# One graph network on one core: where a weighing stands, two added waits on GpSimd, and wider sums

## The chip, the core and the metric

One core of a Trainium2 chip runs the whole program. The metric is the device time in microseconds (us) of one launch. PE is TensorE, PEld its weight load, DVE is VectorE, ACT is ScalarE, POOL is GpSimd, SP is SyncE (here a queue for loads and stores).

## The reference, cut to what matters

There are 12500 nodes of 96 features and 400000 edges sorted by destination. The first layer, which holds everything that the change touches, computes for each edge (h is the normed input):

```
edge_input = concat(h[src], edge_attr)                       # 96 + 32
messages   = gelu(edge_input @ mW1 + mb1) @ mW2 + mb2
gates      = sigmoid(gelu(edge_input @ gW1 + gb1) @ gW2 + gb2)
aggregated = segment_sum(messages * gates, dst)
update     = gelu(concat(h, aggregated) @ uW1 + ub1) @ uW2 + ub2
```

A layer norm follows, and then two graph convolutions in which each node again sums weighted rows of its neighbours, mixes them by a gate and applies a relu.

## The kernel before, in words

**Stages.** A setup and a node stage write `src_table`, which holds `h @ W` for both hidden layers of every node (192 floats a row). The edge stage runs over all edges. An update stage and the two convolutions follow; the change reaches them through the window starts alone.

**The edge stage.** 128 edges are a tile, 4 tiles a quad, 8 tiles a group, and 16 tiles (4 quads, 2 groups) an iteration. There are 196 iterations. The first 4 carry preparations for the convolutions; the other 192 each also build one block set of an adjacency matrix on PE (8 parts, `build_part`), which ACT copies out of PSUM (`keep_part`, L1355) and SP stores. `edge_pass` (L577) gives every engine the same order of iterations; each engine then has its own instruction list, and semaphores alone tie them.

**A quad's way through the engines.** POOL issues four indirect DMAs (L956), each fetching 128 rows of `src_table` into `hid[s]`; `s_gath[s]` counts their landings, 16 for each. PE multiplies the edge attributes (`attr_product`). DVE adds both (`add`, L1656), ACT applies gelu (L1339), DVE takes the gate's dot product (`dot`), ACT a tanh, DVE writes the gate and a one-hot matrix of destinations (`gate`), ACT weighs the hidden rows by the gate (`weigh`, L1352, counted by `s_gated`), and PE sums them by destination into a window of 64 nodes (L1149). There are four `hid` buffers, so quad s of an iteration is gathered only when quad s of the iteration before has been weighed (the wait on `s_gated`, L953). POOL's sequencer takes a wait and hands gathers to the engine ahead of their turn.

**Window sums.** A group's sum stands in its own 64 columns of PSUM. DVE adds it to `acc` at the group's first node (`window_sum`, L1606), a group at a time; PE waits for that (`s_acc`) before it starts the next sum in those columns.

**Loads.** SP loads the source ids of a half iteration (two quads) once both quads that used the same buffer have landed (L702, L703), then the attributes, then starts a store of adjacency blocks (L695).

**Order on ACT.** For quad s: weigh(s), copy of part 2s, tanh(s+1), gelu(s+2), copy of part 2s+1.

Of the kernel before, what the change touches and what calls it, by code (L numbers as in the profile page):

```python
# [26 lines left out]
N = 12500  # L27
# [23 lines left out]
WINDOW_LOG2 = 6  # L51
ACC = NODES + WINDOW
GATE_ROW = D
# [4 lines left out]
WEIGHT_LOADS = 17 + QUAD  # L58
SETUP_STEPS = 21
POOL_CONSTANTS = 12  # L60
# [111 lines left out]
def build(nc, io):  # L172
    ctx = contextlib.ExitStack()
    with ctx:
# [12 lines left out]
        def sb_in(phase, name, shape, dt=F32):  # L187
            return phase.enter_context(nc.sbuf_tensor(name, shape, dt))
# [20 lines left out]
        with contextlib.ExitStack() as edges_phase:  # L209
            rel = sb_in(edges_phase, "rel", [P, TILES])  # L210
            weight = sb_in(edges_phase, "weight", [P, TILES])
            attr = [sb_in(edges_phase, f"attr{b}", [P, 2 * P]) for b in range(GROUPS_PER_ITER)]
            w_attr = sb_in(edges_phase, "w_attr", [P, QUAD * H2])
            lim_g = sb_in(edges_phase, "lim_g", [GB, 8, 4])
            diag = sb_in(edges_phase, "diag", [GB, 5, GB])
            msg_w2_t = sb_in(edges_phase, "msg_w2_t", [D, D + 1])
            upd_bottom = sb_in(edges_phase, "upd_bottom", [D, D])
            iota_z = sb_in(edges_phase, "iota_z", [P, 2 * Z_PAD], F16)
        table_sb = sb("table_sb", [P, BLOCKS * D])

# [147 lines left out]
        iota, gate_w2_now = iota_now[:, :], gate_w2[:, :]  # L368
        sums = [sg[0][:, WINDOW * g:WINDOW * (g + 1)] for g in range(GROUPS_PER_ITER)]
        part_bank = [px, const, sg[1]]  # L370
# [206 lines left out]
        def edge_pass(eng, rounds, iteration, round_end=None, part=None, round_start=None, alone=0, end=None):  # L577

            with eng.Fori(0, rounds) as r:
                n0 = eng.snap(r * ITERS)
                o0 = eng.snap(r * OCTETS)
                w0 = eng.snap(r * OCTET_PAIRS)

                def prepare(c, ahead):
                    done = eng.snap(r * SLICES + c)
                    if part:
                        part(c, done)
                    iteration(c, n0 + c, isinstance(c, int) and c == 0, False, None, ahead)  # L590
                    if end:
                        end(c, done)

                def pair(w, final):
                    for h in range(2):
                        o = eng.snap(w * 2 + h) if not isinstance(w, int) else w * 2 + h
                        last = final and h == 1
                        it = o + BUILD_FROM
                        iteration(it, n0 + it, False, last, (o, eng.snap(o0 + o), h, eng.snap(w0 + w)),
                                  None if last else (o + 1, eng.snap(o0 + o + 1)))  # L600

                if round_start:
                    round_start(r)
                prepare(0, None)
                with eng.Fori(1, SLICES - 1) as c:
                    prepare(c, None)
                prepare(SLICES - 1, (0, o0))
# [42 lines left out]
        def _(sp):  # L650
# [46 lines left out]

            def edges(it, n, first, last, build, ahead):
                for b in range(GROUPS_PER_ITER):
# [204 lines left out]
        def _(pool):  # L904
# [42 lines left out]

            def gather(it, n, first, last, build, ahead):
# [12 lines left out]
            def gather_end(r):  # L961
                wait_apart(pool, s_acc, r * GROUPS + GROUPS)
                gathers_back(pool, s_gath, [gathered(ITERS - 1, QUAD, less) for less in QUAD_SPARED], s_round[0])
# [74 lines left out]
        def _(pe):  # L1038
# [59 lines left out]
            def bank_free(i):  # L1098
# [3 lines left out]
                return max(j for j in range(PARTS) if j % BANKS == i) + 1 - PARTS  # L1102

            def load_places(nb):
                wait_apart(pe, s_pick, nb + 1)
# [24 lines left out]

            def edges(it, n, first, last, build, ahead):
                if build:
# [5 lines left out]
                for s in range(QUADS_PER_ITER):  # L1138
# [6 lines left out]
                    pe.wait_ge(s_gated, QUADS_PER_ITER * n + s + 1)  # L1145
                    if s % 2 == 0 and not (first and s == 0):
                        pe.wait_ge(s_acc, GROUPS_PER_ITER * n + s // 2)
                    for t in range(QUAD):
                        op = nc.tensor.matmul(sums[s // 2][0:ACC_ROWS, :], msg[s % 2][:, t, :],  # L1149
                                              hot[s % 2][:, t, :], start=(s % 2 == 0 and t == 0),  # L1150
                                              stop=(s % 2 == 1 and t == QUAD - 1))
                    op.then_inc(s_seg, 1)
# [3 lines left out]
            def edges_end(r):  # L1156
                pe.wait_ge(s_acc, r * GROUPS + GROUPS)
                pe.wait_ge(s_evac, r * (PARTS * OCTETS) + (PARTS * OCTETS + EVAC_CREDIT))
# [130 lines left out]
        def _(act):  # L1289
# [64 lines left out]

            def keep_part(i, nb, h, w):  # L1355
                q, b = divmod(i, QUAD_PARTS)
                if i == 0:
# [7 lines left out]

            def edges(it, n, first, last, build, ahead):
                if first:
# [29 lines left out]
            def prepared(c, done):  # L1397
# [3 lines left out]
            act.wait_ge(s_rel_out, 32)  # L1401
            edge_pass(act, rounds, edges, lambda r: act.wait_ge(s_acc, r * GROUPS + GROUPS),
                      end=prepared)
# [101 lines left out]
        def _(dve):  # L1505
# [75 lines left out]

            do.did(v.tensor_scalar(top[:, 1:2], top[:, 0:1], 0.0, None, ALU.max))
            do.wait()
# [13 lines left out]
            new_source(CHUNKS - 1, (CHUNKS - 1) % 2)  # L1597

            def add_window(it, n, g, rows, first, s_sum, value, s_done):

                start = dve.value_load(base_i[0:1, bass.ds(it * GROUPS_PER_ITER + g, 1)], min_val=0, max_val=NODES)
                window = acc[0:rows, bass.ds(start, WINDOW)]
                if not first:
                    dve.wait_ge(s_done, GROUPS_PER_ITER * n + g)
                dve.wait_ge(s_sum, value)
                v.tensor_tensor(window, window, sums[g][0:rows, :], ALU.add).then_inc(s_done, 1)  # L1606

# [99 lines left out]

            def window_sum(it, n, g, first):
                add_window(it, n, g, ACC_ROWS, first, s_seg, QUADS_PER_ITER * n + 2 * g + 2, s_acc)

            def edges(it, n, first, last, build, ahead):
                if first:
# [3 lines left out]
                for s in range(QUADS_PER_ITER):  # L1716
                    if s == 2 and ahead:
                        pick_sides(*ahead)
                    gate(it, n, s, not (first and s < 2))
                    if s == 0 and not first:  # L1720
                        window_sum(it - 1, n - 1, 1, False)
                    if s == 2:
                        window_sum(it, n, 0, first)
                    if s < 2 and build:
# [7 lines left out]
                    if s + 2 < QUADS_PER_ITER:  # L1732
                        add(it, n, s + 2)
                    elif not last:
                        add(it + 1, n + 1, s + 2 - QUADS_PER_ITER)
                if last:
                    window_sum(it, n, 1, False)

            def edges_start(r):
                place_windows(Steps(dve, s_shift, r * 3), iota, pass_f[:, bass.ds(r, 1)], None)  # L1740
                wait_apart(dve, s_round[0], r + 1)
# [406 lines left out]
```

## Time and profile before

| what | value |
|---|---|
| median of 3 runs | 8860.19 us (8858.74 to 8863.74) |
| the profiled execution's own time | 8854.84 us |
| its span in the profile | 8852.9 us |
| mean granted TensorE clock | 0.921 |
| busy over the span | PE 83%, POOL 74%, DVE 56%, PEld 54%, ACT 31% |
| gathers of the edge stage (L956) | 3127, 133.5 to 4395.0 us |

The edge stage fills the first half of the span. Busy time of POOL counts its gathers' own durations; the time between one gather and the next is listed as idle, put down to "issue" where nothing in the profile explains it. An engine that is not the bottleneck may be idle at no cost.

### The profile page before, as it was taken

To read this page: it belongs to the slowest core of one execution; us is meant where nothing else is said; L and a number is where in the kernel's file an instruction comes from. 1 tells how busy PE (TensorE), PEld (TensorE's weight loads), DVE (VectorE), ACT (ScalarE), POOL (GpSimd) and SP (SyncE) were. 2 spreads that over 40 slices of the span, in tenths; PEclk is the share of its full clock that TensorE was granted. 3 is DMA by queue.
4 is the path that set the end of the run, shared out by engine and by line. 5 is a ranking of instruction groups with operands and counts; after the bars stand their busy time and mean duration, and the time that the engine had idled before them with its cause. 6 is when DMAs were issued, how large, how long until landed. Compare 5 with 4: busy or idle time off the path is not lost.

```text
span 8852.9 us, 151063 instructions
## 1 busy us (share of the span) xinstructions
PE 7385.9 (83%) x42144; PEld 4759.0 (54%) x42144; DVE 4935.6 (56%) x11836; ACT 2727.5 (31%) x6600; POOL 6519.3 (74%) x6424
## 2 busy tenths in 40 slices
PE   5788888888888888888877888888885888888886
PEld 4566666666666666666643444444444444444443
DVE  6888888888888888888771222222213222222223
ACT  3565665556565666565530000000000000000000
POOL 3677777777777777777657777777775777777774
PEclk8899999999999999999968999999996999999997
DMA  5465655656565666565546777777765777777776
GB/s 164 141 181 176 181 179 179 181 175 181 177 181 176 182 180 179 180 182 176 176 147 203 247 245 253 244 247 245 249 236 184 244 246 252 242 251 253 239 253 207
DMA packets 936184, 1818.04 MB, mean 205 GB/s; under 512 B 280495, under 2 KB 748736, under 8 KB 878448
## 3 DMA queue, kind: packets, MB, share of 16 engines
q10 hardware_dynamic: 65600, 773.65, 23.5%
q1 hardware_dynamic: 618592, 578.41, 20.6%
q0 software_dynamic: 251856, 464.10, 19.9%
q8 instruction: 93, 1.52, 0.1%
q14 instruction: 43, 0.35, 0.0%
HBM read 1361.12 MB, written 454.48 MB: 205 GB/s over the span
## 4 chain that ended last, share of the span: by engine, by line
POOL 41%; issue 22%; DMA 14%; DVE 9%; PE 8%; ACT 3%; DVEq 1%; POOLq 1%; SPq 0%; ACTq 0%
POOL hid L1001 14%; POOL feat_in L1001 11%; POOL hid L956 11%; DMA hid<-src_table,src_ids 8%; POOL rows_more L1001 5%; DVE hid L1656 3%; DVE one_hot_src L1703 2%; PE pa L1093 2%; ACT msg L1352 2%; DMA hid<-in_src 1%; DMA rows_more<-conv_table,hid 1%; PE bd L1126 1%; DVE one_hot_dst L1702 1%; DVE prod L1665 1%; ACT blocks L1361 1%
## 5 line engine op out<-in xcount | busy, mean ns | idle before, releaser
L956 POOL DMA_INDIRECT hid<-src_table,src_ids x3127 | 3248.6, 1039 | 1020.1 <-issue 840.7
L1234 PE MATMUL bd<-ring,table_sb 128*96 128x480 f32 x6272 | 2717.6, 589 | 17.6 <-issue 17.6
L1001 POOL DMA_INDIRECT hid<-conv_table,hid x1596 | 1548.2, 970 | 512.0 <-issue 491.6
L1234 PEld LDWEIGHTS bd<-ring,table_sb 128*96 128x96 f32 x6272 | 1042.2, 171 | 1444.7 <-issue 1444.7
L1944 DVE TENSOR_TENSOR conv_hot<-iota_now,hid 128x512 f32<-128x512 f32 x134 | 92.9, 694 | 2632.0 <-DMA hid<-in_weight 2594.1
L1001 POOL DMA_INDIRECT feat_in<-conv_table,hid x1056 | 1040.7, 985 | 321.9 <-issue 321.0
L1093 PE MATMUL pa<-w_attr,attr 128*128 128x384 f32 x1568 | 698.5, 573 | 560.8 <-DVE hid L1656 541.0
L1126 PE MATMUL bd<-one_hot_dst,one_hot_src 128*128 128x168 bf16 (+1 forms) x10368 | 1112.0, 260 | 0.0
L1339 ACT ACTIVATE hid<-hid 128x768 f32<-128x768 f32 x784 | 660.0, 842 | 879.0 <-DVE hid L1656 839.3
L1126 PEld LDWEIGHTS bd<-one_hot_dst,one_hot_src 128*128 128x128 bf16 x10368 | 930.1, 104 | 0.8
L1703 DVE SCALAR_TENSOR_TENSOR one_hot_src<-iota_lo,side_now 128x384 bf16<-128x384 bf16 x1536 | 930.2, 606 | 0.0
L1352 ACT ACTIVATE msg<-hid,msg 128x96 f32<-128x96 f32 x3136 | 909.2, 363 | 46.1 <-DVE msg L1680 46.1
L1361 ACT ACTIVATE blocks<-bd 128x480 f32<-128x480 f32 (+1 forms) x1152 | 658.7, 572 | 404.9 <-PE bd L1126 396.7
L1459 ACT ACTIVATE buf_b<-pa,mix_b_half 96x448 f32<-96x448 f32 x56 | 35.3, 630 | 2419.4 <-PE pa L1243 2419.4
L1149 PE MATMUL sg<-hot,msg 128*98 128x64 f32 x6272 | 673.7, 251 | 59.5 <-ACT msg L1352 59.5
L1093 PEld LDWEIGHTS pa<-w_attr,attr 128*128 128x128 f32 x1568 | 291.3, 206 | 774.9 <-DVE hid L1656 632.8
L1149 PEld LDWEIGHTS sg<-hot,msg 128*98 128x98 f32 x6272 | 631.4, 172 | 71.9 <-DVE acc L1606 47.3
L1093 PE MATMUL pb<-w_attr,attr 128*128 128x384 f32 x1568 | 599.1, 505 | 27.9 <-DVE hid L1656 27.8
L1001 POOL DMA_INDIRECT rows_more<-conv_table,hid x528 | 498.1, 943 | 161.0 <-issue 160.0
L1656 DVE TENSOR_TENSOR hid<-pa,hid 128x768 f32<-128x768 f32 x392 | 373.6, 953 | 400.4 <-DMA hid<-src_table,src_ids 400.0
L1702 DVE TENSOR_SCALAR one_hot_dst<-iota_z,side_now 128x688 bf16<-128x688 f16 x1152 | 517.5, 449 | 0.0
L1473 ACT ACTIVATE hid<-bd,side_flag 96x480 f32<-96x480 f32 x32 | 21.0, 657 | 1601.7 <-PE bd L1234 1601.7
(248 smaller groups left out, 9204.3 us busy)
## 6 DMA issues: line engine op xcount, KB each, us to landing
ring<-adjacency ACTq DMA_DIRECT2D x448, 1680.0 KB
adjacency<-blocks SPq DMA_DIRECT2D x384, 980.0 KB
attr<-in_attr SPq DMA_DIRECT2D x392, 128.0 KB
hid<-src_table,src_ids POOLq DMA_INDIRECT x3127
hid<-conv_table,hid POOLq DMA_INDIRECT x1596
feat_in<-conv_table,hid POOLq DMA_INDIRECT x1056
conv_table<-table_sb SPq DMA_DIRECT2D x28, 336.0 KB, 2.4
feat_half<-feat_keep SPq DMA_DIRECT2D x56, 168.0 KB
```

Source lines behind the costliest of these rows:

```text
L956: pool.indirect_dma_start(out=hid[s][:, t, :], out_offset=None, in_=src_rows, in_offset=bass.IndirectOffsetOnAxis(ap=src_ids[s // 2][:, j: ...
L1001: pool.indirect_dma_start(out=conv_g[j][slot][:, t, :], out_offset=None, in_=conv_rows[l], in_offset=bass.IndirectOffsetOnAxis(ap=conv_ids ...
L1093: last = nc.tensor.matmul(attr_ps[s % 2][:, 512 * h:512 * h + 2 * H2], attr[s // 2][:, P * (s % 2):P * (s % 2 + 1)], w_attr[:, 2 * H2 * h: ...
L1126: op = nc.tensor.matmul(out[:, :, bass.ds(places[q][t], FAN)], y_s[q][t][:, k, :], z_s[q][t][:, z0:z0 + FAN * m].rearrange("p (b d) -> p b ...
L1149: op = nc.tensor.matmul(sums[s // 2][0:ACC_ROWS, :], msg[s % 2][:, t, :], hot[s % 2][:, t, :], start=(s % 2 == 0 and t == 0), stop=(s % 2 ...
L1234: op = nc.tensor.matmul(side_ps[w].rearrange("r (o z) -> r o z", o=UNIT_OCTETS), table_sb[:, D * k:D * (k + 1)], ring[slot][:, :, OCTET_FA ...
L1339: nc.scalar.activation(flat, flat, ACT.Gelu).then_inc(s_gelu, 1)
L1352: op = nc.scalar.activation(m[:, t, 0:D], hid[s][:, t, 0:D], ACT.Copy, scale=m[:, t, GATE_ROW:GATE_ROW + 1])
L1361: nc.scalar.activation(blocks[h][:, first:first + m, WIDTH * q:WIDTH * (q + 1)], part_bank[i % BANKS][:, 0:WIDTH * m].rearrange("p (b w) - ...
L1656: v.tensor_tensor(pair, attr_ps[s % 2][:, :].rearrange("p (b c) -> p b c", b=2)[:, :, 0:2 * H2], pair, ALU.add).then_inc(s_added, 1)
L1702: v.tensor_scalar(z_s[q][t][:, :], iota_z[:, :], place, None, ALU.is_equal)
L1703: v.scalar_tensor_tensor(out=y_s[q][t][:, :, :], in0=iota_lo[:, :].unsqueeze(1).to_broadcast([P, 3, P]), scalar=side_now[:, 0, QUAD * q + ...
```

## The change

POOL's list of an iteration gets two waits: ahead of quad 0, for the landing of quad 3 of the iteration before; ahead of quad 2, for the landing of quad 1 of the same iteration. ACT's copy of part 2s+1 moves behind the next quad's weighing. The sums of four groups (two iterations) are collected in one strip of 160 PSUM columns, zeroed by one matmul; each group's matmuls write 64 of these columns at an offset that PE reads from a table, and DVE adds the strip once in two iterations. Seven steps on DVE at the start work out the strips' starts and offsets; windows whose offset would be over 96 are moved. Three of the loops are written out for their first iterations.

```diff
             def gather(it, n, first, last, build, ahead, half, span):
                 for s in range(QUADS_PER_ITER):
                     if s % 2 == 0:
                         wait_apart(pool, s_ids[s // 2], 16 * n + 16)
+                    if s == 0 and not first:
+                        wait_apart(pool, s_gath[QUADS_PER_ITER - 1],
+                                   gathered(it - 1, QUAD, QUAD_SPARED[QUADS_PER_ITER - 1]))
+                    if s == 2:
+                        wait_apart(pool, s_gath[1], gathered(it, QUAD, QUAD_SPARED[1]))
                     if not first:
                         wait_apart(pool, s_gated, QUADS_PER_ITER * (n - 1) + s + 1)
...
+            def load_offsets(it):
+                _, offsets = nc.values_load_multi_w_load_instructions(
+                    offset_i[0:1, bass.ds(it * GROUPS_PER_ITER, GROUPS_PER_ITER)], engines=[mybir.EngineType.PE], ...)
+                return offsets
...  # PE, edges
+                offset = load_offsets(it)
...
-                    if s % 2 == 0 and not (first and s == 0):
-                        pe.wait_ge(s_acc, GROUPS_PER_ITER * n + s // 2)
+                    if half == 0 and s == 0:
+                        if not first:
+                            pe.wait_ge(s_acc, span)
+                        nc.tensor.matmul(sums, zero[:, :].to_broadcast([P, ACC_ROWS]), first_base[:, 0:SPAN], start=True, stop=False)
                     for t in range(QUAD):
-                        op = nc.tensor.matmul(sums[s // 2][0:ACC_ROWS, :], msg[s % 2][:, t, :],
-                                              hot[s % 2][:, t, :], start=(s % 2 == 0 and t == 0), ...)
+                        op = nc.tensor.matmul(sg[0][0:ACC_ROWS, bass.ds(offset[s // 2], WINDOW)], msg[s % 2][:, t, :],
+                                              hot[s % 2][:, t, :], start=False, ...)
...  # ACT, edges
                 for s in range(QUADS_PER_ITER):
                     weigh(n, s)
                     if build:
+                        if s > 0 or not (isinstance(build[0], int) and build[0] == 0):
+                            keep_part(2 * s - 1, *build[1:])
                         keep_part(2 * s, *build[1:])
...
-                    if build:
-                        keep_part(2 * s + 1, *build[1:])
+                if last:
+                    keep_part(PARTS - 1, *build[1:])
...  # DVE, setup (four of the seven new steps)
+            do.did(v.tensor_reduce(span_base[:, :], first_base[:, :].rearrange("p (s g) -> p s g", g=SPAN_GROUPS),
+                                   AX.X, ALU.min))
+            do.did(v.tensor_tensor(in_spans[0], in_spans[1], by_span, ALU.subtract))
+            do.did(v.tensor_scalar(offset_i[:, :], base_f[0:1, :], float(LAST_OFFSET), None, ALU.min))
+            do.did(v.tensor_tensor(first_base[:, :], first_base[:, :], base_f[:, :], ALU.subtract))
...  # DVE, edges
+            def span_sum(it, n, span):
+                start = dve.value_load(span_i[0:1, bass.ds(it // SPAN_ITERS, 1)], min_val=0, max_val=N)
+                total = acc[0:ACC_ROWS, bass.ds(start, SPAN)]
+                after(dve, s_acc, span)
+                dve.wait_ge(s_seg, QUADS_PER_ITER * (n + SPAN_ITERS))
+                v.tensor_tensor(total, total, sums, ALU.add).then_inc(s_acc, 1)
...
                     gate(it, n, s, not (first and s < 2))
-                    if s == 0 and not first:
-                        window_sum(it - 1, n - 1, 1, False)
-                    if s == 2:
-                        window_sum(it, n, 0, first)
...
                         add(it, n, s + 2)
                     elif not last:
                         add(it + 1, n + 1, s + 2 - QUADS_PER_ITER)
+                    if s == 0 and half == 0 and not first:
+                        span_sum(it - SPAN_ITERS, n - SPAN_ITERS, span - 1)
```

## Rows read from the trace of the kernel before

**Rows 1.** Page, part 4: chain that ended last, by engine, share of the span.
```profile
POOL 41%; issue 22%; DMA 14%; DVE 9%; PE 8%; ACT 3%; DVEq 1%; POOLq 1%; SPq 0%; ACTq 0%
```
**Rows 2.** Busy time of each engine in two stretches of the edge stage.
```profile
core 0: us, PE busy (x) PEld busy (x) DVE busy (x) ACT busy (x) POOL busy (x), PEclk, DMA share, GB/s
200.00:400.00 200.00, 137.35 (x917) 100.68 (x916) 160.09 (x395) 91.17 (x231) 133.00 (x131) 0.84 0.44 126
...
1000.00:1600.00 600.00, 521.30 (x4032) 401.65 (x4031) 510.64 (x1260) 360.63 (x895) 463.64 (x448) 0.96 0.60 180
```
**Rows 3.** Lines, POOL, 280 to 4370 us: busy, mean ns | idle.
```profile
L956 POOL DMA_INDIRECT hid<-src_table,src_ids x3043 | 3163.7, 1040 | 927.9 <-issue 817.9 <-ACT msg L1352 108.5 <-DMA src_ids<-in_src 1.5
```
**Rows 4.** Waits, 1000 to 4000 us: total us, times, longest us.
```profile
POOL hid L956 <- issue: 598.5, 1964, 0.4
...
POOL hid L956 <- ACT msg L1352: 82.0, 269, 0.3
```
**Rows 5.** Chain of waits, 2000 to 2440 us: start, duration, what.
```profile
2000.33 2.76 DMA hid<-src_table,src_ids
2003.34 1.59 DMA src_ids<-in_src
...
2070.30 4.33 DMA hid<-src_table,src_ids
...
2193.68 2.77 DMA hid<-src_table,src_ids
2196.71 1.64 DMA src_ids<-in_src
...
2241.43 5.46 DMA hid<-src_table,src_ids
...
2386.27 2.64 DMA hid<-src_table,src_ids
2389.16 1.60 DMA src_ids<-in_src
```
**Rows 6.** Chain of waits, 150 to 260 us: a load of ids.
```profile
194.09 3.34 DMA src_ids<-in_src
```
**Rows 7.** Timeline of POOL, 140 to 260 us: first gathers of two iterations.
```profile
162.96 1.05 POOL L956 DMA_INDIRECT hid<-src_table,src_ids  x1 [19.79 <-ACT msg L1352]
...
198.42 0.94 POOL L956 DMA_INDIRECT hid<-src_table,src_ids  x1 [14.57 <-DMA src_ids<-in_src]
```
**Rows 8.** Timeline of ACT, 158 to 168 us: the weighing ahead of 162.96.
```profile
160.98 1.17 ACT L1352 ACTIVATE msg<-hid,msg 128x96 f32<-128x96 f32 x4 [0.24 <-DVE msg L1680]
```
**Rows 9.** Line L956: durations in ns, min/median/max.
```profile
L956 POOL DMA_INDIRECT hid<-src_table,src_ids x3127: 942/947/1836, 133.5 to 4395.0; - x196
```
**Rows 10.** Groups by line, POOL, 198 to 218.7 us and 233.6 to 254.05 us.
```profile
L956 POOL DMA_INDIRECT hid<-src_table,src_ids x16 | 15.8, 988 | 19.1 <-DMA src_ids<-in_src 14.6 <-issue 4.6
L956 POOL DMA_INDIRECT hid<-src_table,src_ids x16 | 15.9, 991 | 19.5 <-DMA src_ids<-in_src 14.9 <-issue 4.6
```
**Rows 11.** Groups by line and shape, 2000 to 2440 us.
```profile
L1093 PE MATMUL pa<-w_attr,attr 128*128 128x384 f32 x165 | 71.4, 559 | 58.7 <-DVE hid L1656 58.6
...
L1149 PE MATMUL sg<-hot,msg 128*98 128x64 f32 x656 | 70.0, 250 | 0.0
...
L1656 DVE TENSOR_TENSOR hid<-pa,hid 128x768 f32<-128x768 f32 x42 | 40.1, 954 | 45.2 <-DMA hid<-src_table,src_ids 45.2
L1361 ACT ACTIVATE blocks<-bd 128x480 f32<-128x480 f32 x62 | 35.4, 571 | 40.2 <-PE bd L1126 39.0 <-issue 1.2
...
L1606 DVE TENSOR_TENSOR acc<-acc,sg 98x64 f32 x41 | 8.9, 218 | 11.7 <-issue 8.5 <-PE sg L1149 1.6
```
**Rows 12.** Line L1106, 2000 to 2440 us: PE's load of six offsets, ns.
```profile
L1106 PEldq TENSOR_LOAD <-side_off x21: 813/817/827, 2003.8 to 2434.2; - x21
```
**Rows 13.** Timeline of DVE and chain of waits, both in 0:200 us.
```profile
31.89 0.56 DVE L1579 COPY first_base<-sg 128x392 f32<-128x392 f32 x1
...
51.21 4.80 DMA x_c<-in_x
```

More of the change, by code:

```diff
@@ L51 @@
 WINDOW_LOG2 = 6
-ACC = NODES + WINDOW
+SPAN_ITERS = 2
+SPANS = ITERS // SPAN_ITERS
+SPAN_GROUPS = GROUPS // SPANS
+LAST_OFFSET = 96
+SPAN = LAST_OFFSET + WINDOW
+ACC = N + SPAN
 GATE_ROW = D
@@ L368, in build @@
         iota, gate_w2_now = iota_now[:, :], gate_w2[:, :]
-        sums = [sg[0][:, WINDOW * g:WINDOW * (g + 1)] for g in range(GROUPS_PER_ITER)]
+        sums = sg[0][0:ACC_ROWS, 0:SPAN]
         part_bank = [px, const, sg[1]]
@@ L589, in prepare @@
                         part(c, done)
-                    iteration(c, n0 + c, isinstance(c, int) and c == 0, False, None, ahead)
+                    iteration(c, n0 + c, c == 0, False, None, ahead, c % SPAN_ITERS, s0 + c // SPAN_ITERS)
                     if end:
@@ L599, in pair @@
                         iteration(it, n0 + it, False, last, (o, eng.snap(o0 + o), h, eng.snap(w0 + w)),
-                                  None if last else (o + 1, eng.snap(o0 + o + 1)))
+                                  None if last else (o + 1, eng.snap(o0 + o + 1)), h,
+                                  eng.snap(s0 + w + BUILD_FROM // SPAN_ITERS))
                 if round_start:
                     round_start(r)
[L604 to L607, printed above, removed]
+                for c in range(SLICES):
+                    prepare(c, (0, o0) if c == SLICES - 1 else None)
                 for w in range(alone):
@@ L696, in store_blocks, with edges @@
                              kept[:, i, :, :]).then_inc(s_block_out[h], 16)
-            def edges(it, n, first, last, build, ahead):
+            def edges(it, n, first, last, build, ahead, half, span):
                 for b in range(GROUPS_PER_ITER):
@@ L946, in _, with gather @@
                 pool.wait_ge(s_table_out[p], 16 * (CHUNKS // 2))
-            def gather(it, n, first, last, build, ahead):
+            def gather(it, n, first, last, build, ahead, half, span):
                 for s in range(QUADS_PER_ITER):
@@ L1102, in bank_free @@
                 return max(j for j in range(PARTS) if j % BANKS == i) + 1 - PARTS
+            def load_offsets(it):
+                _, offsets = nc.values_load_multi_w_load_instructions(
+                    offset_i[0:1, bass.ds(it * GROUPS_PER_ITER, GROUPS_PER_ITER)], engines=[mybir.EngineType.PE],
+                    min_val=0, max_val=LAST_OFFSET, skip_runtime_bounds_check_because="DVE has bounded them")
+                return offsets
             def load_places(nb):
@@ L1129, in build_part, with edges @@
                 op.then_inc(s_built, 1)
-            def edges(it, n, first, last, build, ahead):
+            def edges(it, n, first, last, build, ahead, half, span):
+                offset = load_offsets(it)
                 if build:
@@ L1355, in keep_part @@
             def keep_part(i, nb, h, w):
+                if i < 0:
+                    i, nb, h = i + PARTS, nb - 1, 1 - h
                 q, b = divmod(i, QUAD_PARTS)
@@ L1364, in keep_part, with edges @@
                     ACT.Copy).then_inc(s_evac, 1)
-            def edges(it, n, first, last, build, ahead):
+            def edges(it, n, first, last, build, ahead, half, span):
                 if first:
@@ L1401, in _ @@
             act.wait_ge(s_rel_out, 32)
-            edge_pass(act, rounds, edges, lambda r: act.wait_ge(s_acc, r * GROUPS + GROUPS),
+            edge_pass(act, rounds, edges, alone=1, round_end=lambda r: act.wait_ge(s_acc, r * SPANS + SPANS),
                       end=prepared)
@@ L1597, in _ @@
             new_source(CHUNKS - 1, (CHUNKS - 1) % 2)
[L1599 to L1606, printed above, removed]
             def place_windows(do, slots, shift, flag):
@@ L1706, in spread_sides, with edges @@
                                            op0=ALU.is_equal, op1=ALU.mult).then_inc(s_yz, 1)
-            def window_sum(it, n, g, first):
-                add_window(it, n, g, ACC_ROWS, first, s_seg, QUADS_PER_ITER * n + 2 * g + 2, s_acc)
-            def edges(it, n, first, last, build, ahead):
+            def span_sum(it, n, span):
[4 more added lines that the diff above has]
+                v.tensor_tensor(total, total, sums, ALU.add).then_inc(s_acc, 1)
+            def edges(it, n, first, last, build, ahead, half, span):
                 if first:
```

38 lines of the change are left out of this document (30 added, 8 removed).

## The prediction, made before the change was run

> **What bounds the kernel now.** I read the chain of waits first: 41% of the span is POOL and 22% is "issue" [rows 1], so the question is what POOL does between its instructions. The windows by stage come next. In 600 us of steady edge stage POOL is listed busy for 463.64 us in 448 gathers, PE for 521.30 and DVE for 510.64 [rows 2]; by that table PE looks like the bound. The groups by line correct it: from 280 to 4370 us the 3043 gathers took 3163.7 us, and the idle time ahead of them sums to 927.9 [rows 3]. Together that is 4091.6 us of a stretch of 4090, so POOL is always either in a gather or in the 927.9/3043 = 0.305 us between two. The waits say that this 0.3 us is no wait: over 3000 us no gap put down to "issue" was longer than 0.4 us, and none put down to the weighing longer than 0.3 [rows 4]. So POOL issues gathers end to end: 1.040 + 0.305 = 1.345 us each, 16 to an iteration, 21.5 us. The other engines wait for it; DVE's wait ahead of `add` is for a gather's landing [rows 11].
>
> **The added waits on POOL.** After the 8 gathers of two quads, POOL now waits until the last of them has landed. A gather's landing comes well after its instruction ends, and until now POOL was by then two gathers further on. Three gathers that end a pair of quads can be told in the chain, because SP's load of ids, which needs both quads landed, stands right behind them: they landed 2.76, 2.77 and 2.64 us after they started [rows 5], mean 2.72. Gathers with no such load behind them took 4.33 and 5.46 us [rows 5]; these are not the ones that the new waits ask for.
>
> When POOL has run dry, the next gather isn't immediate either. The ids landed at 194.09 + 3.34 = 197.43 us [rows 6] and the gather behind them started at 198.42 [rows 7]: 0.99 us. A weighing ended at 160.98 + 1.17 = 162.15 [rows 8] and its gather started at 162.96 [rows 7]: 0.81. The wait on landings stands ahead of the one on `s_gated`, as the one on ids does, so I take 0.99. From the start of the last gather of a pair to the start of the next one it is then 2.72 + 0.99 = 3.71 us in place of 1.345: 2.365 us more at each wait. Queued behind it in POOL's list are all later gathers, and every other engine waits for those.
>
> There are 195 + 196 = 391 such waits. In iterations 1 to 4 POOL stood dry ahead of its first gather anyway (19.79 and 14.57 us in the two shown [rows 7]), so four waits are free there, and the five ahead of quad 2 in iterations 0 to 4 I count free too, since DVE's preparation of side edges follows. 382 x 2.365 = +903 us. From below: landing 2.64, restart 0.81, so 2.105 each, +804. From above: a landing of 5.46 each time, 5.105 each, +1950. I take 2.72 because those rows are the gathers in question.
>
> The Trainium skill (DMA: Bandwidth & Descriptors, "Anatomy of one DMA — SWDGE (gpsimd) path") fits one such DMA at 2.0 us and its bytes over 436e3 per us. For 128 rows of 768 bytes that is an estimate of 2.23 us, where the trace has 2.72; by it the waits would cost 382 x (2.23 + 0.99 - 1.345) = 716 us.
>
> **The length of a gather.** Its median is 0.947 us and its minimum 0.942 [rows 9], its mean 1.040 [rows 3]; in two early iterations, where DVE did other work, 0.988 and 0.991 [rows 10]. So 16 x 0.093 = 1.49 us an iteration come on top of the floor. In steady state DVE is busy 510.64/600 = 85% of the time. With iterations near 26 us the same work makes 70%, and gathers meet it that much less: 1.49 x (1 - 0.70/0.85) = 0.26 us less, in 191 iterations -50 us. Bounds: nothing, or all of it, 1.49 x 191 = -285.
>
> **The wider sums.** DVE gives up four adds of 0.218 us [rows 11] in two iterations for one of 160 columns, by the nearest row (0.218 for 64) an estimate of 0.35. DVE isn't the bound, so 0; were it the bound, (4 x 0.218 - 0.35)/2 = 0.26 us an iteration, -50 us. PE gets a zeroing matmul in two iterations, between 0.250 (64 columns) and 0.559 us (384) [rows 11], and a load of two offsets in each; six offsets take 0.817 [rows 12], which bounds it from above. PE needs 521.30/28 = 18.6 us an iteration (448 gathers are 28 iterations), so 19.7 at most, against 26. One order is worse than before: DVE adds the strip only behind `add` of quad 2, which waits for that quad to land. PE's first sum of every second iteration, and the builds and attribute products queued behind it, stand until then: a quad's gathers (4 x 1.345), the pause (2.365), the add and the strip, some 9 us in two iterations. 2 x 19.7 + 9 = 48.4 us of 52: it fits, and POOL's pauses are the cover. Where the cover is gone, each us that PE lacks in an iteration costs 191. Value 0, range 0 to +170 (the rival below).
>
> **The weighing ahead of the copy.** A copy takes 0.571 us, and ACT waits for PE ahead of many of them [rows 11]; this now stands behind the weighing. What the weighing releases is POOL's next gather of that quad, and POOL never waited for it [rows 4]. With pauses it waits less still. Behind the moved copy stand tanh, gelu and PE's part 2s+2; 0 for all of it, hidden by POOL.
>
> **The setup.** Seven more steps on DVE, five of 392 columns like the copy of 0.56 us [rows 13] and two of a few elements: under 3.5 us. The node stage behind it is held by loads of x a little later (4.80 us at 51.21 [rows 13]), so I count 1. The loops that are written out I count at nothing.
>
> **Sum.** The profiled execution took 8854.84 us: + 903 - 50 + 1 = 9709. The median of the three runs lies 5 us above that execution, so I say 9710 for a median too, which leaves the 5 us in the range.
>
> **Rivals.**
> *Landings come late.* SP starts a store of blocks just behind each pair, and if it now meets the gathers that end a pair, every second wait sees 4.33 us [rows 5] and not 2.72: 191 x 1.61 = +308, 10017 us. For it: the slow rows exist. Against: in the three rows of pairs the store was in the same place.
> *Gathers fall to their floor.* If the pauses take up all that DVE does to gathers, the whole 285 us come back: 9709 - 235 = 9474. For it: the mean does follow DVE's load [rows 10]. Against: DVE works on through the gathers, since it has quads in hand. The Trainium skill (SBUF — State Buffer, "SBUF: two separate sides") has GpSimd locked out of writing descriptors while certain DVE instructions hold a shared port; the trace's 1.040 against 0.947 agrees with a stall of that kind, and by that rule a gather in a pause-free neighbourhood of DVE is at 0.947.
> *PE becomes the bound.* In 200 to 400 us, where PE was less busy, its granted clock was 0.84, against 0.96 in steady state [rows 2]. PE at that level needs 18.6 x 0.96/0.84 = 21.3 us, with the load, the zeroing and the 4.5 us of standing 26.9: 0.9 us over the forecast's iteration, +170, 9880. Against: two of these terms are upper bounds.
> *The waits cost nothing: not slower.* POOL's sequencer runs ahead of its engine, and it is held by the weighing of the quad it wants to refill. If that weighing ended later than the landing of the pair just gathered, the new wait would find its count reached. Then gathers go on at 1.345 us, and the time is the old one less DVE's spared adds meeting fewer gathers: 8850. It decides from the point where a quad's way from gather to weighing is as long as a whole iteration. Against: then POOL would have waited for the weighing before, and it didn't [rows 4].
>
> **How the numbers follow.** Forecast 0.78, late landings 0.07, floor 0.06, PE 0.04, not slower 0.05. The range: from 9480, just over the floor case, to 9960, which takes in PE's case and part of the late landings (0.65 us more at each wait). About 0.2% is what a measurement of this kernel can tell from no change. All cases but the last are slower by over 5%; of the last I give 0.02 to faster, 0.03 to the same.
>
> **What would show it.** Right: POOL's gaps ahead of the first gathers of quads 0 and 2 near 2.6 us, put down to a gather's landing, some 380 of them; other gaps still 0.305; iterations near 26 us; a last gather near 5245 us in place of 4395.0 [rows 9]; the stages after it as long as before; PE busy a smaller share. Wrong: gaps of 0.3 us only; gathers with a mean below 0.97; PE's waits for `acc` filling the stage; an edge stage as long as before.

## The result, and the profile after

The changed kernel takes 9702.34 us (median of 8 runs, 9697.5 to 9712.51), the kernel before 8862.24 on the same chip (median of 8, 8851.43 to 8866.57): a ratio of 1.095, 95% interval 1.0938 to 1.0961. The forecast was 9710, slower.

Busy time of each engine and the chain's shares by engine, on the page of the kernel after:

```profile
span 9688.6 us, 150247 instructions
...
PE 7689.6 (79%) x42340; PEld 4999.3 (52%) x42341; DVE 4898.1 (51%) x11551; ACT 2704.8 (28%) x6600; POOL 6406.0 (66%) x6424
...
POOL 47%; issue 25%; DMA 15%; PE 6%; DVE 3%; ACT 1%; POOLq 1%; DVEq 0%; SPq 0%; ACTq 0%
```

POOL and "issue" take more of the chain than in [rows 1], though every engine is busy a smaller share. Where POOL's time went is in one row of part 5 of each page (count | busy us, mean ns | idle us before). Before:

```profile
L956 POOL DMA_INDIRECT hid<-src_table,src_ids x3127 | 3248.6, 1039 | 1020.1 <-issue 840.7
```

After:

```profile
L970 POOL DMA_INDIRECT hid<-src_table,src_ids x3127 | 3135.8, 1003 | 1968.2 <-issue 890.6
```

The same 3127 gathers have 948.1 us more idle time ahead of them and are busy for 112.8 us less: 835.3 us. The span grew from 8852.9 to 9688.6, by 835.7. So the whole loss stands in this one row, and what is left to explain is those two differences.

Waits of POOL, 1000 to 4000 us, after (total us, times, longest us):

```profile
POOL hid L970 <- issue: 524.4, 1620, 2.1
POOL hid L970 <- DMA hid<-src_table,src_ids: 469.7, 176, 3.3
POOL hid L970 <- ACT msg L1375: 149.1, 57, 2.7
```

In [rows 4] no gap was over 0.4 us. Now 176 + 57 = 233 are long, with a mean of (469.7 + 149.1)/233 = 2.66 us; 3000 us hold 116 iterations of 25.87 us, so two to an iteration. POOL's timeline shows their places (start, duration; in brackets the idle time ahead):

```profile
2003.47 0.94 POOL L970 DMA_INDIRECT hid<-src_table,src_ids  x1 [2.63 <-DMA hid<-src_table,src_ids]
2004.72 0.94 POOL L970 DMA_INDIRECT hid<-src_table,src_ids  x1 [0.30 <-issue]
...
2012.21 0.95 POOL L970 DMA_INDIRECT hid<-src_table,src_ids  x1 [0.30 <-issue]
2015.74 1.49 POOL L970 DMA_INDIRECT hid<-src_table,src_ids  x1 [2.58 <-ACT msg L1375]
...
2029.28 0.94 POOL L970 DMA_INDIRECT hid<-src_table,src_ids  x1 [2.70 <-ACT msg L1375]
...
2042.23 0.94 POOL L970 DMA_INDIRECT hid<-src_table,src_ids  x1 [2.62 <-DMA hid<-src_table,src_ids]
2045.25 1.07 POOL L970 DMA_INDIRECT hid<-src_table,src_ids  x1 [2.07 <-issue]
```

Eight gathers 0.30 us apart, then a pause. Those named after ACT's weighing are the same pauses: POOL looks at `s_gated` right behind the landing wait, and the view names the one of the two whose count moved last. The weighing that POOL needs had ended at least 2.3 us before each pause began. The 2.07 us ahead of the second gather after a pause is a gap of another kind: there are 28, one every 104 gathers (24 of 2.07 us, four of 1.6 to 1.9), and none in the kernel before.

The chain of waits, 2000 to 2440 us, after (start, duration):

```profile
2038.67 2.61 DMA hid<-src_table,src_ids
...
2078.81 2.65 DMA hid<-src_table,src_ids
```

The first landed at 2041.28; the next gather starts at 2042.23, 0.95 us later. These are the two parts of a pause.

Windows, 1000 to 1600 us, after (columns as in [rows 2]):

```profile
1000.00:1600.00 600.00, 465.81 (x3340) 359.94 (x3339) 416.28 (x1003) 294.91 (x740) 370.59 (x369) 0.87 0.49 148
```

369 gathers where [rows 2] have 448; every other engine fell with them, and TensorE's granted clock from 0.96 to 0.87 (a mean over two levels, 1.2 and 2.4 GHz) while PE was busy 78% of the stretch instead of 87%.

### The profile page after: what moved, and what is told of

It reads as the page before. It is cut to its first block, busy times and chain, and to the rows that moved or that the text cites. A ratio compares the mean times of both kernels' runs of the same rounds, so it can differ in the third digit from the quotient of the medians.

```text
span 9688.6 us, 150247 instructions
## 1 busy us (share of the span) xinstructions
PE 7689.6 (79%) x42340; PEld 4999.3 (52%) x42341; DVE 4898.1 (51%) x11551; ACT 2704.8 (28%) x6600; POOL 6406.0 (66%) x6424
## 4 chain that ended last, share of the span: by engine, by line
POOL 47%; issue 25%; DMA 15%; PE 6%; DVE 3%; ACT 1%; POOLq 1%; DVEq 0%; SPq 0%; ACTq 0%
POOL hid L970 19%; POOL hid L1015 12%; DMA hid<-src_table,src_ids 11%; POOL feat_in L1015 11%; POOL rows_more L1015 5%; DMA hid<-in_src 2%; DMA rows_more<-conv_table,hid 1%; PE bd L1146 1%; PE sg L1172 1%; POOLq L570 1%; ACT msg L1375 1%; PE pa L1107 1%; DVE hid L1691 1%; DMA out_nodes<-s_c 0%; DMA hid<-conv_table,hid 0%
## 5 line engine op out<-in xcount | busy, mean ns | idle before, releaser
L970 POOL DMA_INDIRECT hid<-src_table,src_ids x3127 | 3135.8, 1003 | 1968.2 <-issue 890.6
L1146 PE MATMUL bd<-one_hot_dst,one_hot_src 128*128 128x168 bf16 (+1 forms) x10368 | 1169.9, 269 | 0.0
L1107 PE MATMUL pa<-w_attr,attr 128*128 128x384 f32 x1568 | 768.4, 623 | 393.8 <-DVE hid L1691 377.8
L1146 PEld LDWEIGHTS bd<-one_hot_dst,one_hot_src 128*128 128x128 bf16 x10368 | 978.7, 108 | 8.7
L1172 PE MATMUL sg<-hot,msg 128*98 128x64 f32 x6272 | 741.3, 268 | 38.5 <-ACT msg L1375 38.5
L1172 PEld LDWEIGHTS sg<-hot,msg 128*98 128x98 f32 x6272 | 716.1, 190 | 47.2 <-issue 34.0
L1107 PEld LDWEIGHTS pa<-w_attr,attr 128*128 128x128 f32 x1568 | 338.4, 239 | 599.7 <-DVE hid L1691 429.4
L1170 PE MATMUL sg<-first_base,zero 128*98 128x160 f32 x196 | 83.5, 530 | 650.1 <-DVE acc L1749 641.3
L1737 DVE TENSOR_SCALAR one_hot_dst<-iota_z,side_now 128x688 bf16<-128x688 f16 x1152 | 491.3, 427 | 0.0
```

The costliest lines, as they stand in the source:

```text
L970: pool.indirect_dma_start(out=hid[s][:, t, :], out_offset=None, in_=src_rows, in_offset=bass.IndirectOffsetOnAxis(ap=src_ids[s // 2][:, j: ...
L1107: last = nc.tensor.matmul(attr_ps[s % 2][:, 512 * h:512 * h + 2 * H2], attr[s // 2][:, P * (s % 2):P * (s % 2 + 1)], w_attr[:, 2 * H2 * h: ...
L1146: op = nc.tensor.matmul(out[:, :, bass.ds(places[q][t], FAN)], y_s[q][t][:, k, :], z_s[q][t][:, z0:z0 + FAN * m].rearrange("p (b d) -> p b ...
L1172: op = nc.tensor.matmul(sg[0][0:ACC_ROWS, bass.ds(offset[s // 2], WINDOW)], msg[s % 2][:, t, :], hot[s % 2][:, t, :], start=False, stop=(h ...
L1737: v.tensor_scalar(z_s[q][t][:, :], iota_z[:, :], place, None, ALU.is_equal)
```

## The experiments

Theory: the loss is POOL's two drains per iteration, each priced landing + restart less what would else be queued. Rivals: the wider sums or the moved copy carry part of it; the waiting instruction itself costs; landings come late because of SP's stores.

**1. The change without POOL's two waits**

```
-                    if s == 0 and not first:
-                        wait_apart(pool, s_gath[QUADS_PER_ITER - 1],
-                                   gathered(it - 1, QUAD, QUAD_SPARED[QUADS_PER_ITER - 1]))
-                    if s == 2:
-                        wait_apart(pool, s_gath[1], gathered(it, QUAD, QUAD_SPARED[1]))
```

> The changed kernel without its two landing waits on POOL; the wider sums and the moved copy stay. Theory (the pauses behind each pair of quads are the whole loss): all of POOL's gaps are back at 0.305 us and the time is that of the kernel before, 8850 to 8870 us. Rival (PE's first sum of two iterations, which stands behind DVE's strip, delays the weighing past POOL's need, which was met 2.6 to 5 us ahead before): POOL waits for the weighing, each us of an iteration costs 191, so 8900 to 9050. Rival (the wider sums carry the loss): 9700.

Measured: 8864.03 us, ratio 1.0004 (0.9994 to 1.0014). POOL's lines, 280 to 4370 us:

```profile
L965 POOL DMA_INDIRECT hid<-src_table,src_ids x3039 | 3164.1, 1041 | 926.9 <-issue 901.7 <-ACT msg L1370 23.0 <-DMA src_ids<-in_src 2.1
```

This is [rows 3] again to within 2 us. Wider sums, zeroing matmul, strip add, offset loads and the moved copy together neither help nor hurt, to within 0.15%, while POOL issues end to end.

**2. The kernel before with the two waits alone**

```
+                    if s == 0 and not first:
+                        wait_apart(pool, s_gath[QUADS_PER_ITER - 1],
+                                   gathered(it - 1, QUAD, QUAD_SPARED[QUADS_PER_ITER - 1]))
+                    if s == 2:
+                        wait_apart(pool, s_gath[1], gathered(it, QUAD, QUAD_SPARED[1]))
```

> The kernel before with the two landing waits on POOL and nothing else. Theory: two pauses of 2.66 us an iteration, 9690 to 9720 us. Rival (the sums or the moved copy carry part of it): under 9600. If the sums and the copy helped the changed kernel under the pauses, this one is slower than 9702.

Measured: 9675.5 us, ratio 1.0921 (1.0903 to 1.0939). POOL's lines, 280 to 5200 us:

```profile
L961 POOL DMA_INDIRECT hid<-src_table,src_ids x3055 | 3054.9, 1000 | 1866.0 <-DMA hid<-src_table,src_ids 985.7 <-issue 819.5 <-ACT msg L1357 60.8
```

The waits alone give the loss. This kernel is 27 us below the changed one, so the sums and the copy didn't help under the pauses. Its pauses are 2.63 and 2.61 us where the changed kernel has 2.67 and 2.65, which over 382 pauses is 16 of the 27, and its gathers are 0.002 us shorter, another 7. The runs don't overlap (9670 to 9686 against 9697 to 9712), but the intervals of the two ratios touch (1.0939 and 1.0938), so whether the rest of the change costs a little once POOL pauses stays open.

**3. The waits ask for three of the quad's four gathers**

The fourth gather of a quad gets a semaphore of its own, so that POOL restarts while that one is under way. The waits of SP and DVE for a whole quad are split to match (not shown).

```
-                        ).then_inc(s_gath[s], 16)
+                        ).then_inc(s_tail[s] if t == QUAD - 1 else s_gath[s], 16)
...
-                                   gathered(it - 1, QUAD, QUAD_SPARED[QUADS_PER_ITER - 1]))
-                    if s == 2:
-                        wait_apart(pool, s_gath[1], gathered(it, QUAD, QUAD_SPARED[1]))
+                                   gathered(it - 1, QUAD - 1, QUAD_SPARED[QUADS_PER_ITER - 1]))
+                    if s == 2 and not first:
+                        wait_apart(pool, s_gath[1], gathered(it, QUAD - 1, QUAD_SPARED[1]))
...
```

> The changed kernel with the fourth gather of each quad on a semaphore of its own, so that POOL's two waits ask for the first three gathers of a quad only, and one gather is still in flight when they pass. Theory (the price is landing + restart less what is still queued): the next gather starts 2.72 + 0.97 = 3.69 us after the start of the third, and 2.38 after that of the fourth, in place of 1.31: 1.07 more at each of 382 waits, +409, about 9250. Rival (a wait on POOL costs by itself, whatever it asks for): 9700.

Measured: 9342.84 us, ratio 1.0538 (1.0521 to 1.0556), 93 above what the theory gave. POOL's timeline, 2000 to 2034 us:

```profile
2003.91 1.20 POOL L974 DMA_INDIRECT hid<-src_table,src_ids  x1 [0.30 <-issue]
2005.41 0.95 POOL L974 DMA_INDIRECT hid<-src_table,src_ids  x1 [0.30 <-issue]
2010.06 0.94 POOL L974 DMA_INDIRECT hid<-src_table,src_ids  x1 [3.70 <-DMA hid<-src_table,src_ids]
...
2022.48 0.94 POOL L974 DMA_INDIRECT hid<-src_table,src_ids  x1 [1.27 <-DMA hid<-src_table,src_ids]
...
2033.82 1.15 POOL L974 DMA_INDIRECT hid<-src_table,src_ids  x1 [1.64 <-DMA hid<-src_table,src_ids]
```

SP's timeline, same kernel:

```profile
2004.32 0.41 SPq L705 DMA_DIRECT2D adjacency<-blocks  x1
```

Ahead of quad 2 the mean gap over the stage is 1.26 us, near the theory's 1.375. Ahead of quad 0 it is 2.24, and it goes by where SP's store of 980 KB starts. In 49 of the 191 gaps the store starts between 0.5 us ahead of the awaited third gather and 0.4 us behind that gather's start, as at 2004.32 for the gather at 2003.91: those gaps are 3.2 us and more, with a median of 3.5. In 30 gaps the store is 1.2 to 1.5 us ahead, and the median is 2.8. In the other 112 no store is so near, and the median is 1.5. Late landings, the prediction's first rival, are real in this kernel; they aren't in the changed one.

**4. The same waits, for the quad before**

```
-                        wait_apart(pool, s_gath[QUADS_PER_ITER - 1],
-                                   gathered(it - 1, QUAD, QUAD_SPARED[QUADS_PER_ITER - 1]))
+                        wait_apart(pool, s_gath[QUADS_PER_ITER - 2],
+                                   gathered(it - 1, QUAD, QUAD_SPARED[QUADS_PER_ITER - 2]))
...
-                        wait_apart(pool, s_gath[1], gathered(it, QUAD, QUAD_SPARED[1]))
+                        wait_apart(pool, s_gath[0], gathered(it, QUAD, QUAD_SPARED[0]))
```

> The changed kernel with the same two waits, but each asks for the landing of the quad before (quad 0 ahead of quad 2, quad 2 ahead of the next quad 0). Theory: that landing plus the restart, 4.28 + 0.97 = 5.25 us at the slow end, is met about when the four gathers in between are done (4 x 1.31 = 5.2), so no pause: 8850 to 8900. Rival (a wait on POOL costs by itself): 2 x 0.25 us an iteration, 95 us, if it is what a gather is longer by at a quad's start; 9700 if it is the drain of the sequencer.

Measured: 8866.87 us, ratio 1.0004 (0.9994 to 1.0013). POOL's waits, 1000 to 4000 us:

```profile
POOL hid L970 <- issue: 639.7, 2083, 1.3
POOL hid L970 <- DMA hid<-src_table,src_ids: 32.6, 107, 0.3
```

The waiting instruction costs nothing that shows: the gaps put down to a landing are the usual 0.3 us. What costs is that the count is reached only once POOL's list has run dry.

**5. The kernel before without DVE's product for `one_hot_src`**

```
...
+                    if not (isinstance(o, int) and o == 0):
+                        op.then_inc(s_yz, 1)
+                        continue
...
```

> The kernel before, in which DVE writes the one-hot products of the sources (the 0.606 us instruction with two SBUF inputs, eight in an iteration) for the first block set only; later ones reuse them, so the adjacency is wrong. It asks what lengthens a gather beyond 0.947 us. Theory (DVE's instructions do, this one by about a quarter of its own time): the mean falls from 1.040 to about 0.97, the iteration by 1.2 us, the time to about 8640. Rival (the gathers are long for reasons of their queue): mean still 1.04, 8860.

Measured: 8737.39 us, ratio 0.9857 (0.9841 to 0.9874); 8640 was expected. POOL's lines, 280 to 4250 us:

```profile
L956 POOL DMA_INDIRECT hid<-src_table,src_ids x3041 | 3043.7, 1001 | 926.8 <-issue 840.2 <-ACT msg L1352 78.6 <-DMA src_ids<-in_src 7.9
```

Without that instruction a gather's mean falls from 1.040 to 1.001 us, with the gaps unchanged. That is 0.04 of the 0.093 us above the floor; the expectation had 0.97.

**6. A wait behind every quad**

```
-                    if s == 2:
-                        wait_apart(pool, s_gath[1], gathered(it, QUAD, QUAD_SPARED[1]))
+                    if s > 0:
+                        wait_apart(pool, s_gath[s - 1], gathered(it, QUAD, QUAD_SPARED[s - 1]))
```

> The changed kernel with a landing wait behind every quad in place of every second. Theory (each wait costs 2.35 us of pause and 0.13 us at the gather behind it, and gives back some length of gathers): iteration 30.6 us, about 10590. Rival (landings of quads 0 and 2 are late, 4.3 us, since the store of blocks runs then): two of the four waits cost 1.6 us more, about 11200. Rival (a second wait in a half iteration is partly hidden): under 10300.

Measured: 10902.94 us, ratio 1.23 (1.2279 to 1.232), between the two expectations. POOL's timeline:

```profile
2011.49 0.94 POOL L970 DMA_INDIRECT hid<-src_table,src_ids  x1 [2.65 <-DMA hid<-src_table,src_ids]
...
2019.18 0.94 POOL L970 DMA_INDIRECT hid<-src_table,src_ids  x1 [2.65 <-DMA hid<-src_table,src_ids]
...
2026.81 0.94 POOL L970 DMA_INDIRECT hid<-src_table,src_ids  x1 [2.62 <-DMA hid<-src_table,src_ids]
...
2030.87 0.95 POOL L970 DMA_INDIRECT hid<-src_table,src_ids  x1 [0.30 <-issue]
2035.74 0.94 POOL L970 DMA_INDIRECT hid<-src_table,src_ids  x1 [3.93 <-DMA hid<-src_table,src_ids]
```

The landing of the gather at 2030.87 in the chain of waits, and SP's timeline:

```profile
2030.87 3.92 DMA hid<-src_table,src_ids
```

```profile
2011.75 0.41 SPq L704 DMA_DIRECT2D adjacency<-blocks  x1
...
2029.58 0.41 SPq L704 DMA_DIRECT2D adjacency<-blocks  x1
```

Three pauses of an iteration are as long as in the changed kernel; ahead of quad 3 the mean is 3.87 (3.89 from the sixth iteration on). There the awaited gather starts at 2030.87, 1.3 us behind a store. The store at 2011.75 lies 3.8 us ahead of the next awaited gather (2015.59) and does no harm: 2.65. Over the stage the gap's median is 3.96 us with a store 1.2 to 1.4 us ahead of the awaited gather (174 times), 2.73 with one 2 to 3 us ahead, and 2.65 at 3.5 to 4 us.

**7. The same product in three short instructions, in the kernel before**

```
-                    v.scalar_tensor_tensor(out=y_s[q][t][:, :, :], in0=iota_lo[:, :].unsqueeze(1).to_broadcast([P, 3, P]),
-                                           scalar=side_now[:, 0, QUAD * q + t:QUAD * q + t + 1],
-                                           in1=side_now[:, 1:4, QUAD * q + t].unsqueeze(2).to_broadcast([P, 3, P]),
-                                           op0=ALU.is_equal, op1=ALU.mult).then_inc(s_yz, 1)
+                    at = QUAD * q + t
+                    for k in range(3):
+                        op = v.tensor_scalar(y_s[q][t][:, k, :], iota_lo[:, :], side_now[:, 0, at:at + 1],
+                                             side_now[:, 1 + k, at:at + 1], ALU.is_equal, ALU.mult)
+                    op.then_inc(s_yz, 1)
```

> The kernel before, with the one-hot product of a source made by three instructions that compare 128 columns with one scalar and multiply by another (one SBUF input each, some 0.17 us by the 0.449 us of 688 columns) in place of one of 0.606 us with two SBUF inputs. Theory (the second SBUF input is what stalls GpSimd): gathers shorten to 0.97 to 1.0 us, 8640 to 8750, faster than both kernels. Rival (short fast instructions stall GpSimd as much): 8850 to 8950.

Measured: 8776.18 us, ratio 0.9901 (0.9884 to 0.9917), faster than both kernels. POOL's lines, 280 to 4290 us, then DVE's, 1000 to 1600 us:

```profile
L956 POOL DMA_INDIRECT hid<-src_table,src_ids x3044 | 3084.0, 1013 | 927.6 <-issue 867.9 <-ACT msg L1352 56.1 <-DMA src_ids<-in_src 3.7
...
L1705 DVE TENSOR_SCALAR one_hot_src<-iota_lo,side_now 128x128 bf16<-128x128 bf16 x684 | 180.6, 330 | 0.0
```

The kernel before, DVE's lines of the same 600 us:

```profile
L1703 DVE SCALAR_TENSOR_TENSOR one_hot_src<-iota_lo,side_now 128x384 bf16<-128x384 bf16 x224 | 135.6, 606 | 0.0
```

DVE spends 3 x 0.330 = 0.99 us in place of 0.606 for each product, and yet a gather's mean falls from 1.040 to 1.013: DVE's busy time alone doesn't set how long a gather gets; which instruction DVE uses counts. The Trainium skill (SBUF — State Buffer, "Who interferes with whom") has a DVE instruction with two SBUF inputs contend with a GpSimd instruction that reads SBUF, and one with a single input, outside certain fast modes, not. The runs agree in direction: by the edit, the long instruction reads two tiles, each short one a single tile and two scalars. They don't isolate that reason: a short instruction is also another operation and half as long, no run here shows that a gather, which takes its ids from SBUF, counts as one that reads it, and 1.013 with three instructions is still above the 1.001 with none.

**8. Only the wait ahead of quad 2**

```
-                    if s == 0 and not first:
-                        wait_apart(pool, s_gath[QUADS_PER_ITER - 1],
-                                   gathered(it - 1, QUAD, QUAD_SPARED[QUADS_PER_ITER - 1]))
```

> The changed kernel with the wait ahead of quad 2 only. Theory (the waits add up singly): half of the loss, about 9280. Rival (as in the run with one gather in flight, another period shifts the store of blocks onto the gathers waited for, and half of the landings take 4 to 5 us): about 9450.

Measured: 9291.89 us, ratio 1.0485 (1.0463 to 1.0506). POOL's waits, 1000 to 4000 us:

```profile
POOL hid L967 <- DMA hid<-src_table,src_ids: 295.5, 112, 2.8
```

Half of the waits give half of the loss (432 of 840 us, each against its own runs of the kernel before), at 295.5/112 = 2.64 us each. A pause keeps its price when the other is gone.

**9. The sums and the moved copy, without waits, with the product in short instructions**

The edits of experiments 1 and 7 together.

> The changed kernel without landing waits, and with the one-hot product of a source in three instructions: the two parts that speak for a faster kernel. Theory (POOL is the bound; DVE's work counts by how much it lengthens gathers): the wider sums take 0.26 us of two-input work from DVE in an iteration, some 15 us less than the product alone did, 8760. Rival (PE's first sum of two iterations stands behind DVE's strip, and DVE is now busier, so the weighing comes later than POOL needs it): 8800 to 8900.

Measured: 8748.95 us, ratio 0.9873 (0.9857 to 0.989), the fastest of the versions that still build the adjacency; its interval meets that of experiment 7, so the sums' own share isn't shown. POOL's lines, 280 to 4260 us, and its waits, 1000 to 4000 us:

```profile
L965 POOL DMA_INDIRECT hid<-src_table,src_ids x3044 | 3046.7, 1001 | 934.7 <-issue 849.0 <-ACT msg L1370 72.9 <-DMA src_ids<-in_src 12.8
...
POOL hid L965 <- ACT msg L1370: 57.7, 172, 1.3
```

POOL now has waits for the weighing of up to 1.3 us, where [rows 4] have 0.3: the next bound is near.

**10. Experiment 6 with both stores of blocks issued together**

```
-                            store_blocks(o - 2, nb - 2, h, b)
+                            for i in range(2 if b == 0 else 0):
+                                store_blocks(o - 2, nb - 2, h, i)
```

> The kernel with a wait behind every quad, with both stores of blocks started behind quads 2 and 3 (in the first half of the next iteration) in place of one in each half. Theory (a store in flight makes a landing late): the gap ahead of quad 3 falls from 3.87 to about 2.65 us, and those ahead of quads 1 or 2 rise over 3.5. Rival (quad 2 lands late for another reason, such as its ids or attributes): the gap ahead of quad 3 stays at 3.87.

Measured: 11357.28 us (one run). POOL's timeline:

```profile
2223.89 0.94 POOL L971 DMA_INDIRECT hid<-src_table,src_ids  x1 [2.67 <-DMA hid<-src_table,src_ids]
...
2227.95 0.95 POOL L971 DMA_INDIRECT hid<-src_table,src_ids  x1 [0.30 <-issue]
2235.14 0.94 POOL L971 DMA_INDIRECT hid<-src_table,src_ids  x1 [6.25 <-DMA hid<-src_table,src_ids]
```

Its landing in the chain of waits, and SP's timeline:

```profile
2227.95 6.24 DMA hid<-src_table,src_ids
```

```profile
2226.66 1.02 SPq L704 DMA_DIRECT2D adjacency<-blocks  x2
```

The expectation named the wrong quad: SP's part for the first pair runs one iteration behind POOL, so both stores fall on quad 2 and the gap ahead of quad 3 grows instead of vanishing, from 3.89 to a mean of 6.33; the others stay at 2.64 to 2.69. The lateness grew with the number of stores, in this one run. That it goes with where a store starts is shown by the gaps sorted by that distance in experiments 3 and 6, not by this edit, which left the stores on the same gather.

## Why the prediction was right

**The bound.** POOL issues end to end, and a wait on it reaches the end. Shown: the row of POOL accounts for 835.3 of 835.7 us, experiments 1 and 2 put the loss on the waits, and experiment 8 puts half of it on one of them.

**The pauses.** Forecast 382 x 2.365 = 903. From the sixth iteration on, the timeline gives 191 gaps of 2.673 us ahead of quad 0 and 191 of 2.652 ahead of quad 2, where others have 0.305: 191 x 2.368 + 191 x 2.347 = 901. The rows of pairs in [rows 5], not the longer rows between them, were the right price; the chain after shows 2.61 and 2.65 for a landing. The Trainium skill's fit (DMA: Bandwidth & Descriptors, "Anatomy of one DMA — SWDGE (gpsimd) path"), an estimate of 2.23 us here, stayed too low.

One part of this was luck. The three rows of pairs all end quad 1, so they price the wait ahead of quad 2; the prediction had no row for the wait ahead of quad 0. SP's timeline before, 1990 to 2250 us, shows what set these rows apart from the rows of 4.33 and 5.46 us:

```profile
1993.43 0.41 SPq L695 DMA_DIRECT2D adjacency<-blocks  x1
...
2069.28 0.41 SPq L695 DMA_DIRECT2D adjacency<-blocks  x1
...
2241.85 0.41 SPq L695 DMA_DIRECT2D adjacency<-blocks  x1
```

The pair's gather at 2000.33 starts 6.9 us behind a store. The gathers of those two rows, at 2070.30 and 2241.43, end quad 2 and start 1.0 us behind one and 0.4 us ahead of one. The wait ahead of quad 0 came out at the same price because the changed kernel's stores stay clear of its gathers too, which the prediction didn't work out.

**The gathers' length.** This step failed in size. Forecast -50 us (1.040 to 1.024), measured 1.002: 191 x 16 x 0.038 = -116. DVE's share did fall as forecast, from 85% to 416.28/600 = 69%, but its work and the lengthening aren't proportional, as experiments 5 and 7 show. The product is issued as often per iteration after as before, and experiment 2, without the wider sums, has gathers as short (1.000). The timelines of POOL and DVE, laid over each other from the sixth iteration on, show where the change sits. Before, 1363 of 3056 gathers overlap a `one_hot_src` product and take 1.140 us in the mean, the others 0.959. After, 950 overlap one and take 1.100, the others 0.958. So fewer gathers meet the product and each meeting lengthens them less; together that is 0.037 of the 0.038 us. Of the product's time, 82% fell into a gather before and 52% after: part of it now falls into the pauses. That isn't the whole cause, since in experiment 2 it is still 72% (1252 gathers, 1.073 us); why a meeting then costs less stays open. A long gather also meets more by its length, so this places the change and doesn't price the product.

**What was missing.** The 28 gaps right behind restarts, 2.02 us in the mean: 28 x 1.72 = +48. They are in experiment 2 as well (28, of 2.07), so they show with the pauses; what holds POOL there no view shows. The sum of the three terms is 901 + 48 - 116 = 833, near the row's 835.3. The two misses of +48 and -66 nearly cancel. That is luck, and it is why 9710 is within 8 us of the median (9702.34), and the sum of 9709 within 19 of the profiled execution (9690.52).

**Sums and copy at 0.** Shown for a POOL that issues end to end (experiment 1). Under the pauses some 27 us, 0.3%, stay open (experiment 2). PE's standing for the strip did stay covered: the weighings that POOL needs ahead of its pauses came at least 2.3 us early. Waits of all engines and groups by shape, after, 1000 to 4000 and 2000 to 2440 us:

```profile
PE sg L1170 <- DVE acc L1749: 380.6, 58, 7.8
...
L1170 PE MATMUL sg<-first_base,zero 128*98 128x160 f32 x18 | 7.7, 530 | 61.2 <-DVE acc L1749 61.2
...
L1749 DVE TENSOR_TENSOR acc<-acc,sg 98x160 f32 x9 | 2.9, 322 | 1.4 <-issue 0.5
```

The new zeroing takes 0.530 us (bounds 0.250 and 0.559), the strip's add 0.322 (estimate 0.35). PE stands 380.6/58 = 6.6 us for the strip in two iterations (forecast some 9).

**The setup.** 1 us was counted; the first gather came at 136.9 us instead of 133.5 [rows 9]. In the experiments' traces it lies between 132.6 and 137.1, so that term isn't settled, and it is small.

**The rivals.** Late landings: not in the changed kernel, where no pause from the sixth iteration on is over 3.4 us and all but two are under 2.8; its stores start at least 4.1 us ahead of the awaited gathers (2003.89 and 2020.51 are 8.3 and 5.1 ahead). They are real in experiments 3, 6 and 10, where a store starts within 1.5 us of the awaited gather. Floor: went 0.038 of 0.093 us of the way. PE as the bound: its clock did fall, to 0.87, but 465.81/(369/16) = 20.2 us of PE are in an iteration of 25.9. Waits that cost nothing: that is experiment 4, with a count from one quad earlier.

## What to carry to other kernels

Where one engine issues end to end, as POOL does here, a wait of that engine for its own last transfer cost landing + restart less what would else have been queued, each time, and nothing hid it; the same wait for a transfer four older was free. So price such a wait from chain rows of the very transfers it asks for, and look at what the awaited transfers start behind. To speed such an engine up, look for what lengthens its instructions: here another engine's choice of instruction was worth 1%.

## What the runs showed of the hardware

- A Pool queue that ran dry mostly started its next gather 0.95 to 0.98 us after the awaited landing.
- A gather whose landing was 2.6 to 2.7 us took 3.9 when one store of 980 KB had started 1.3 us before it, and 6.2 when two had (one run); 3.8 us behind a store, nothing of it was left.
- A gap of some 2.07 us ahead of the second gather behind a pause, once in 104 gathers. It goes by gathers and not by pauses: experiment 6, with twice the pauses, has 28 too, and experiment 8, with pauses ahead of quad 2 only, has 14, 208 gathers apart. In the kernel before, where POOL never pauses, it is absent; with the waits of experiment 4, which ask for one quad earlier, eight gaps of up to 1.3 us stand in the same place. Its cause stays open.
- DVE's product of two tiles lengthens gathers on GpSimd: their mean is 1.040 us with it, 1.001 without. Three short instructions in its place, 0.99 us of DVE against 0.606, leave 1.013.
